# Graph network messages: the second layer's bias is laid into PSUM by VectorE and ScalarE instead of TensorE

**Trace summary.** One profiled execution on the slowest core, in us unless ns is written; L12 is line 12 of the kernel. 1 busy time (PEld: TensorE's weight loads), 2 busy tenths in 40 slices (PEclk: granted clock), 3 DMA queues, 4 the chain that ended last, 5 costly groups with the idle time before them and its releaser, 6 DMA issues.

```text
span 1906.8 us, 53907 instructions
## 1 busy us (share of the span) xinstructions
PE 1664.8 (87%) x15435; PEld 1451.6 (76%) x15435; DVE 1557.7 (82%) x3400; ACT 1234.4 (65%) x2106; POOL 1157.5 (61%) x1202
## 2 busy tenths in 40 slices
PE   4767888877778776679999999999999999999986
PEld 3445677666666664469999999999999999999964
DVE  5778999886666767678888888888888888888876
ACT  5024678898788883456666666666666666666641
POOL 4212456666656551267777777777777777777720
PEclk9899999998778887889999999999999999999999
DMA  4023467888788771555544455544445545444511
GB/s 100 20 53 73 107 128 142 144 146 140 140 137 146 141 141 36 154 149 139 140 137 138 140 138 140 137 138 139 139 138 138 138 140 139 139 138 138 139 50 34
DMA packets 141711, 236.32 MB, mean 124 GB/s; under 512 B 27965, under 2 KB 92561, under 8 KB 141626
## 3 DMA queue, kind: packets, MB, share of 16 engines
q0 software_dynamic: 49632, 142.89, 30.8%
q1 hardware_dynamic: 91994, 92.45, 21.8%
HBM read 185.52 MB, written 10.66 MB: 103 GB/s over the span
## 4 chain that ended last, share of the span: by engine, by line
PE 55%; DVE 1%; issue 1%; ACT 0%; DMA 0%; POOL 0%; ACTq 0%; DVEq 0%; POOLq 0%
PE ps L1263 10%; PE ps L1262 10%; PE ps L1268 10%; PE ps L1246 9%; PE psA L1280 6%; PE ps L1254 5%; PE ps L1241 5%; PE ps L990 1%; PE ps L1001 1%; PE ps L998 1%; PE psA L1009 0%; DVE x L1062 0%; DMA ga<-table_a,idx 0%; ACT u L1023 0%; POOL ga L1217 0%
## 5 line engine op out<-in xcount | busy, mean ns | idle before, releaser
L1217 POOL DMA_INDIRECT ga<-table_a,idx x784 | 776.0, 990 | 244.9 <-issue 215.3
L615 POOL DMA_INDIRECT head_n<-scr_eye,row_at x250 | 296.9, 1188 | 321.8 <-PE psC L664 224.9
L1317 ACT ACTIVATE h<-ps 128x512 bf16<-128x512 f32 x392 | 234.0, 597 | 301.6 <-PE ps L1268 301.6
L1262 PE MATMUL ps<-wm_hi,h_hi 128*128 128x256 f32 x1568 | 421.5, 302 | 0.2 <-ACT h_hi L1313 0.2
L1263 PE MATMUL ps<-wm_lo,h_hi 128*128 128x256 f32 x1568 | 385.0, 279 | 0.0
L1403 DVE SCALAR_TENSOR_TENSOR rest<-ps,h 128x512 f32<-128x512 f32 x392 | 268.8, 686 | 125.7 <-ACT h L1317 125.7
L1262 PEld LDWEIGHTS ps<-wm_hi,h_hi 128*128 128x128 f32 x1568 | 295.0, 188 | 23.6 <-ACT h_hi L1313 1.2
L1263 PEld LDWEIGHTS ps<-wm_lo,h_hi 128*128 128x128 f32 x1568 | 295.9, 189 | 1.6
L673 PE MATMUL psC<-ring_n,ring_m 128*126 x1180 | 237.2, 332 | 55.4 <-DVE ring_n L862 33.0
L1397 DVE SCALAR_TENSOR_TENSOR h_lo<-ps,h_hi 128x512 fp32r<-128x512 f32 x392 | 264.3, 691 | 3.7 <-ACT h_hi L1313 3.7
L1313 ACT ACTIVATE h_hi<-ps 128x512 fp32r<-128x512 f32 x392 | 234.0, 597 | 35.2 <-PE ps L1246 9.1
(11 more groups left out here) (192 smaller groups left out, 2591.7 us busy)
## 6 DMA issues: line engine op xcount, KB each, us to landing
dstb<-scr_dst SPq DMA_DIRECT2D x196, 126.0 KB
cnt<-stage SPq DMA_DIRECT2D x125, 195.3 KB
cnt<-stage SPq DMA_DIRECT2D x125, 109.9 KB
ga<-table_a,idx POOLq DMA_INDIRECT x784, 3.1
bw<-table_b SPq DMA_DIRECT2D x196, 63.0 KB
table_b<-cnt SPq DMA_DIRECT2D x12, 336.0 KB
head_n<-scr_eye,row_at POOLq DMA_INDIRECT x250, 7.1
table_a<-pr SPq DMA_DIRECT2D x12, 224.0 KB
```

Of the source, the lines that this page charges most:

```text
L615: pool.indirect_dma_start(head_n[:, w % HEADS, s, :], None, scr_eye, bass.IndirectOffsetOnAxis(ap=row_at[:, w % ROWS_AT, s:s + 1], axis=0) ...
L1217: pool.indirect_dma_start(ga[:, u, k, :], None, table_a, bass.IndirectOffsetOnAxis(ap=idx[:, u, k:k + 1], axis=0)).then_inc(gathered[u][k] ...
L1262: pe.matmul(ps2[q][:, t % 2, :], hi, w_hi[:, k, :], start=False, stop=True, skip_group_check=True)
L1317: act.activation(h2[0][:, u % 2, 2 * q:2 * q + 2, :], ps2[q][:, :, :], ACT.Relu).then_inc(part1_ready, 1)
```

**Timings so far.**

- time, median of 3: 1902.23 us (1896.53 to 1905.86)
- the profiled execution: 1908.56 us, span 1906.8 us
- TensorE matmul busy: 1664.8 us (87%)
- VectorE busy: 1557.7 us (82%)
- ScalarE busy: 1234.4 us (65%)
- GpSimd busy: 1157.5 us (61%)
- mean granted TensorE clock: 0.945 of full speed

**Computes.**

```python
x = _layernorm(x + attention_layer(x, edges))
row, col = src, dst
msg_in = concatenate([x[row], x[col]], -1)          # 100000 x 256
h = relu(msg_in @ Wm1 + bm1)                        # 256 hidden
h = relu(h @ Wm2 + bm2)                             # <- bm2 is the bias of this change
messages = h @ Wm3 + bm3
agg = segment_sum(messages, col) / count
upd = relu(concatenate([x, agg], -1) @ Wn1 + bn1) @ Wn2 + bn2
out = _layernorm(x + (x + upd))
```

**Patch.** The bias is also loaded, in float32 and spread over all 128 partitions, into a new tile `bias_f`. TensorE lays the bias into both banks once, ahead of the loop. After that VectorE copies `bias_f` into `ps2[0]` between its two `rest` operations, and ScalarE copies it into `ps2[1]` after its second `part2`; `hidden2` of the next group waits for both by semaphores, the second only ahead of the second bank's matmuls. The two bias matmuls of each group are gone.

```diff
+        bias_f = sb("bias_f", [P, 2, H], fp32)
+        bias_in = sem("bias_in")
+        seeded = [sem(f"seeded{q}") for q in range(2)]
...
+            for c in range(2):
+                sp.dma_start(bias_f[:, c, :], bm2.rearrange("(o h) -> o h", o=1).broadcast_to([P, H])).then_inc(bias_in, 16)
...
+            def bias_rows(q):
+                return pe.matmul(ps2[q][:, :, :].rearrange("p t h -> p (t h)"), ones_b[:, :], bias_b[:, :, :].rearrange("p t h -> p (t h)"),
+                                 start=True, stop=True, skip_group_check=True)
+            for q in range(2):
+                bias_rows(q).then_inc(seeded[q], 1)
+
             def hidden2(n, u):
-                for q in range(2):
-
-                    pe.wait_ge(rest_ready, (n + u) * 2 + q + 1)
-                    pe.matmul(ps2[q][:, :, :].rearrange("p t h -> p (t h)"), ones_b[:, :], bias_b[:, :, :].rearrange("p t h -> p (t h)"),
-                              start=True, stop=True, skip_group_check=True)
+                pe.wait_ge(seeded[0], n + u + 1)
                 pe.wait_ge(hi_ready, (n + u) * 2 + 2)
                 for q in range(2):
                     tiles = (2 * q, 2 * q + 1)
+                    if q == 1:
+                        pe.wait_ge(seeded[1], n + u + 1)
...
                 if last:
                     aggregate(n, GUN - 1)
+                    for q in range(2):
+                        pe.wait_ge(seeded[q], n + GUN + 1)
...
+            def seed(n, u):
+
+                act.wait_ge(rest_ready, (n + u) * 2 + 4)
+                act.activation(ps2[1][:, :, :], bias_f[:, :, :], ACT.Copy).then_inc(seeded[1], 1)
...
                     part2(n, u, 0)
                     part2(n, u, 1)
+                    seed(n, u)
...
+            def seed(n, u):
+
+                dve.wait_ge(rest_ready, (n + u) * 2 + 3)
+                dve.tensor_copy(ps2[0][:, :, :], bias_f[:, :, :]).then_inc(seeded[0], 1)
...
                     rest(n, u, 0)
+                    seed(n, u)
                     rest(n, u, 1)
```

More of the change, by code:

```diff
@@ L1329, in _ @@
             act.activation(agg_flat, T.ident[:, 0:1].broadcast_to([P, 2 * NPAD]), ACT.Copy, scale=0.0).then_inc(agg_cleared, 1)
+            act.wait_ge(bias_in, 32)
             def body(n, i, first, last):
@@ L1375, in _ @@
             dve.wait_ge(setup_done, 5)
+            dve.wait_ge(bias_in, 32)
             dve.sem_inc(lo_ready, 4)
```

**Effect.** New time over old: 1.0062, so slower.

The changed kernel takes 1911.8 us (median of 14 runs, 1898.98 to 1926.28) against 1901.53 us before (14 runs, 1894.03 to 1905.92). The ratio is 1.0062, 95% interval 1.0038 to 1.0087: slower by 12 us, or 7 to 17 us by the interval (the medians are 10 us apart), with the 392 bias matmuls of TensorE's groups gone.

What follows compares the result with a forecast made beforehand. VectorE, with the added copy and its wait, was taken to bound the message loop at 5.29 us a group against 5.19: +20 us over 196 groups, rounded down a little to 1920 us, 8 times in 10 between 1892 and 1958.

Steps and rivals of the forecast that it cites:

- TensorE's saving: Message loop: two bias matmuls less per group, 0.59 us of busy time, on no remaining loop, so no gain.
- TensorE's own need: TensorE's work per group in the message loop without the bias matmuls: 4.6 to 4.8 us, against a 5.19 us period.
- the two loops that the new copies make: Message loop: one through VectorE's copy, 5.29 us a group, one through ScalarE's copy, 5.23 us; both as long as the old period.
- ScalarE's loop: Second part1, part2, copy into the second bank, next part1: copy 0.14 us too late, 5.09 + 0.14 = 5.23 us a group.
- VectorE's loop: VectorE's work per group, 4.56 us, plus its copy into PSUM, 5.24 us, plus a 0.05 us wait: 5.29 us.
- the sum: Whole message loop: (5.29 - 5.19) x 196 groups = +20 us, rounded down a little to 1920 us.
- The forecast of the copy's end: ScalarE's copy, after part2 of 1.14 us and taking about 0.60 us, would have the second bank seeded at 1309.38.
- The price of VectorE's copy: VectorE's 128x512 float32 copy into PSUM: 0.68 to 0.69 us, as rows of that size with float32 operands.
- the rival of a 0.35 us copy: VectorE's copy about 0.35 us, ScalarE's hidden: 5.05 us a group, kernel 1875 us; faster in all had chance 0.16.

**Why the prediction was right, and which of its terms were not.**

The main cause: the copy of the bias that ScalarE makes behind its other work comes too late for the second bank, and TensorE waits for it in every group. With that copy cut in half and nothing else touched, the stretch of the message loop (from the first to the last aggregation matmul) fell from 1015.4 to 1002.1 us, 13.3 us or 0.07 us for each of 196 groups.

The account of the loop: taking out the matmuls gave 4.4 us (1006.4 to 1002.0 us, measured with no bias at all), and the wait for ScalarE's copy took 13.3 us. That makes 8.9 us, and the loop grew by 9.0. The whole kernel lost 12 us by the ratio, with an interval from 7 to 17 us, so nothing beyond the loop need be at work. A later start of the loop may add about 3 us; that isn't shown, as the point on the start says.

- **That TensorE's saving lies on no loop that remains was right, for a reason that the prediction didn't have.** It took TensorE's own need to be 4.6 to 4.8 us a group without the bias matmuls, and saw only the two loops that the new copies make. But with all of the bias left out, and no copy anywhere, a group still took 5.15 us instead of 5.18. TensorE's records said 200.00 of 200 us busy before, but beside that ran a loop almost as long, from hidden1 over ScalarE's part1 and both highs to hidden2 and the next hidden1. In the kernel without a bias hidden1 starts at 1301.49 us, both highs have ended 2.12 us later (1303.61), hidden2 starts 0.14 us after that and takes 2.90 us: 5.16 us. In the kernel before, the bias matmuls filled a wait in this loop:

```profile
1305.63 0.39 PE L1241 MATMUL ps<-hot_t,bw 126*128 126x512 bf16 x1
...
1306.49 1.25 ACT L1313 ACTIVATE h_hi<-ps 128x512 fp32r<-128x512 f32 x2
...
1307.56 0.59 PE L1254 MATMUL ps<-bias_b,ones_b 65*128 65x512 bf16 x2
...
1307.80 0.46 PE L1262 MATMUL ps<-wm_hi,h_hi 128*128 128x256 f32 x1
```

  The second high ends at 1306.49 + 1.25 = 1307.74, and the first matmul that needs it starts at 1307.80, with the bias matmuls just ahead of it.

- **ScalarE's loop was right in mechanism, and its size came out right by two errors that cancel.** The loop runs from part1 over high, part2, the copy and the second bank's matmuls to the next part1. It was forecast at 5.23 us, as 5.09 us and a bias that comes 0.14 us late, and the mean group took 5.22. With only ScalarE's copy in the kernel it was slow too, 1915.34 us. But 5.09 us was one short group of the kernel before: the group ahead of it took 5.28 us (part1 at 1300.54 and 1305.82), the mean 5.18. And without the wait a group of the changed kernel takes 5.15 us, so the wait is 0.07 us and not 0.14. The forecast of the copy's end added up durations on ScalarE, 1.14 and 0.60 us, whose records overlap: part2 and the copy took 1.63 us together (1307.71 to 1309.34).

- **VectorE's loop, which carried the sum, was mis-sized: 5.29 us forecast, at most 5.05 us measured.** The step that failed took VectorE's busy time, 4.56 us, as time that it needs, and added 0.68 us for the copy and 0.05 us for its wait. But the records of VectorE overlap: a rest of 0.68 us is followed by the next operation after 0.60 us. The Trainium skill says why, in "Perfetto Trace Analysis", section "DVE / Act Engine Instruction": the reported window reaches to the acknowledgement of the writes, and the next instruction may begin its prefetch before that; the trace agrees, with steps of 0.60 us for records of 0.68 us. With VectorE's copy alone VectorE was busy 198.66 of 200 us and the kernel took 1901.03 us, the time of before. So a share of 99% was no proof that VectorE was the limit.

- **The price of VectorE's copy was right, that of its wait was not.** The copy took 0.695 us against 0.68 forecast. The wait for the rest ahead of it had been put at 0.05 us with no row behind it; the copy started 0.73 us after that rest where 0.60 us is usual, 0.13 us more. So the rival of a 0.35 us copy, which would have brought 1875 us, failed twice: on the price, and because even with no copies at all the kernel took 1896.96 us. The Trainium skill, "VectorE: DVE Perf Modes", section "Why PSUM operands drop a tier", states that a float32 operation with any operand in PSUM runs at one element per cycle. The trace agrees so far as the copy, with one input, was no faster than the rest of the same size, with two (0.695 and 0.684 us).

- **The start of the loop was missed; what it costs is open.** ScalarE and VectorE wait for two more loads ahead of the loop, and ScalarE's first indices, which start the gathers, stand behind that wait. Before:

```profile
808.42 5.48 ACT L1329 ACTIVATE agg<-ident 128x6336 f32<-128x6336 f32 x1 [5.56 <-PEq L387]
813.81 0.47 ACT L1325 ACTIVATE idx<-edge_keys 128x4 int32<-128x4 f32 x4
```

  After:

```profile
801.22 5.48 ACT L1345 ACTIVATE agg<-ident 128x6336 f32<-128x6336 f32 x1 [5.36 <-PEq L387]
809.54 0.49 ACT L1341 ACTIVATE idx<-edge_keys 128x4 int32<-128x4 f32 x4 [2.85 <-DMA bias_f<-in_L_gnn_bm]
```

  From ScalarE's first operation of the stage to its indices there are 8.32 us, and 5.39 us before: 2.9 us once. No run took this wait away alone. The kernel with no bias and the one with half a copy keep it, and still came out 5.2 and 5.8 us below the kernel before, more than the 4.4 and 4.3 us that their loops gained. That speaks against a cost of 3 us, without ruling it out.

- **Why the sum was higher than the measurement, and what was luck.** Forecast were +18 us, measured +12. The sum put the loss at 0.10 us per group and laid it to VectorE's loop, which wasn't at work; the stretches of the two traces differ by 9.0 us, 0.05 us per group, and that comes from ScalarE's loop. By ScalarE's loop alone the prediction would have had (5.23 - 5.19) x 196 = +8 us. So the direction was right by a mechanism that the prediction named and left out of its sum, and that 1920 us came near 1911.8 is in part luck.

One thing that ScalarE's loop alone doesn't explain: with the copy moved ahead of ScalarE's two part2 the kernel stayed slow (1915.02 us). Its end was early enough, but part2, part3 and then low came late, and VectorE, with its own copy, had no room to catch up. With VectorE's copy taken out as well, and that bank's bias laid by TensorE again, the same early copy gave 1903.43 us. So VectorE's copy isn't free: it uses up the slack that would hide the other one.

**What to carry to other kernels.**

Before work is taken from an engine that reads as 100% busy, look for a loop through another engine that is just as long: here hidden1, high and hidden2 closed in 5.16 us, in a kernel whose groups took 5.18 us, and leaving the work out altogether gained 4.4 us of 1900. Work that is moved to an engine with idle time has a due time as well as a price: 0.59 us a group on ScalarE, 65% busy, cost the loop 13.3 us at the end of ScalarE's round. Earlier in the round, and with VectorE free to take up the delay, the kernel took 1903.43 us against 1900.95 us before, which the noise doesn't tell apart. And compare an engine's round by the starts of its instructions, not by the sum of their durations.

**What the runs showed of the hardware.**

- VectorE's records overlap by some 0.08 us each: operations of 0.68 to 0.69 us on 128x512 float32 start 0.60 us apart when none waits, and a round of ten operations fitted in 5.05 us, in a kernel whose groups took 5.15 us and whose VectorE was booked as 99% busy.
- ScalarE's copy of float32 from SBUF to PSUM took 0.592 us for 512 columns and 0.380 us for 256; halving it took away 0.21 us.
- On VectorE an operation that waits for the one right ahead of it starts later than one that doesn't. In the kernel with half of ScalarE's copy, VectorE's copy, which waits for the first rest, started 0.73 us after it (1304.97 to 1305.70), and low, which doesn't wait for the second rest, 0.60 us after that one (1306.30 to 1306.90).
- A matmul that waits for another engine can show as a longer record and no idle time: eight matmuls of each group stand on the line of the waiting one, and their mean was 299 ns with ScalarE's full copy and 290 ns with half of it. 8 x 9 ns is 0.07 us, the whole wait.
